# Moving the token factor of the second normalisation behind its matmuls, and an output bias into the residual tile

## What was changed

L1's norm no longer multiplies x2 by the token factor before the up-projection. Its squares go to a tile of their own; the mean becomes four products with the squares as stationary operand and one column of mean_w moving, so that it comes out as one number per token on the partitions (128x2). The factor r3 is computed on 128x2, and applied as the scale of the gelu and, for the value half, inside the quantisation factors. The high part of h3 is made by ScalarE straight from x2_new with the channel scale, the low part by VectorE as one fused operation for each chunk. In the gate stage ScalarE adds f_alpha times out_b to x1, so residual_2 is two fused operations in place of four.

```diff
--- before.py
+++ after.py
@@ -201,9 +201,10 @@
         act_hi = sb("act_hi", [P, 3, T], F32R)
         act_lo = sb("act_lo", [P, 3, T], F32R)
         x2_new = sb("x2_new", [P, DC, T])
-        h3 = sb("h3", [P, DC, T])
+        sq3 = sb("sq3", [P, DC, T])
         h3_lo = sb("h3_lo", [P, DC, T], F32R)
-        y3 = sb("y3", [P, T])
+        y3 = sb("y3", [P, TT])
+        r3 = sb("r3", [P, TT])
         h3_hi = sb("h3_hi", [P, DC, T], F32R)
 
         x2 = sb("x2", [P, DC, T])
@@ -231,7 +232,7 @@
 
         n1_act, n1_pe, n1_dve = sem("n1_act", 3), sem("n1_pe"), sem("n1_dve", 6)
         n2_act, n2_pe, n2_dve, n2_hi = sem("n2_act", 3), sem("n2_pe"), sem("n2_dve", 7), sem("n2_hi")
-        n3_act, n3_pe, n3_dve, n3_hi = sem("n3_act", 3), sem("n3_pe"), sem("n3_dve", 7), sem("n3_hi")
+        n3_act, n3_pe, n3_dve, n3_hi, n3_lo = sem("n3_act", 3), sem("n3_pe"), sem("n3_dve", 4), sem("n3_hi", DC), sem("n3_lo", DC)
         n4_act, n4_pe, n4_dve = sem("n4_act", 2), sem("n4_pe", 2), sem("n4_dve", 5)
         q_mm, k_mm, v_mm = sem("q_mm"), sem("k_mm"), sem("v_mm", TT)
         qk_hi, qk_lo, v_ready = sem("qk_hi", 2), sem("qk_lo", 2), sem("v_ready", 2)
@@ -239,9 +240,9 @@
         max_t, max_row = sem("max_t"), sem("max_row")
         s_mm, s_exp, pv_mm = sem("s_mm", 16), sem("s_exp", 16), sem("pv_mm", 4)
         den_act, o_dve = sem("den_act", 4), sem("o_dve", 16)
-        wo_mm, x1_dve = sem("wo_mm"), sem("x1_dve", 2)
+        wo_mm, x1_dve, x1_bias = sem("wo_mm"), sem("x1_dve", 2), sem("x1_bias", DC)
         g_mm, g_silu, g_dve, g_hi, g_lo = (sem(n, FC) for n in ("g_mm", "g_silu", "g_dve", "g_hi", "g_lo"))
-        fo_mm, x2_dve = sem("fo_mm", FC), sem("x2_dve", 4)
+        fo_mm, x2_dve = sem("fo_mm", FC), sem("x2_dve", DC)
         u_mm, u_gelu, u_dve = sem("u_mm", 8), sem("u_gelu", 8), sem("u_dve", 8)
         q_dve, qT_mm, qT_dve = sem("q_dve", 14), sem("qT_mm", 2), sem("qT_dve", 2)
         d_mm, y_dve, yT_mm, x3_dve, x2_cp = sem("d_mm", TT), sem("y_dve", 2), sem("yT_mm"), sem("x3_dve"), sem("x2_cp")
@@ -355,7 +356,7 @@
                         load_res(a)
                     if f:
                         if f.follows():
-                            sp.wait_ge(n3_dve.sem, n3_dve.at(f, back=1))
+                            sp.wait_ge(n3_lo.sem, n3_lo.at(f, back=1))
                         sp.dma_start(par_f[:].rearrange("p k c -> p (k c)"),
                                      batch_of(cond_dram, f)[:, F_ALPHA * DC:(L1_SCALE + 1) * DC]).then_inc(par_f_dma.sem, 16)
                     if g:
@@ -610,16 +611,20 @@
                     mm.then_inc(fo_mm.sem, 1)
 
                 def norm_g(b):
+
                     pe.wait_ge(n3_act.sem, n3_act.at(b, 1))
-                    mean(bank[5][:, 0:T], h3[:]).then_inc(n3_pe.sem, 1)
+                    for t in range(TT):
+                        for c in range(DC):
+                            mm = pe.matmul(bank[5][:, t:t + 1], sq3[:, c, t * P:(t + 1) * P], mean_w[:, 0:1],
+                                           start=(c == 0), stop=(c == DC - 1))
+                    mm.then_inc(n3_pe.sem, 1)
 
                 def up(b, n):
                     t, c = n // UC, n % UC
                     if n == 0:
                         if starts(b):
                             pe.wait_ge(w_lo.sem, 20)
-                        pe.wait_ge(n3_dve.sem, n3_dve.at(b))
-                        pe.wait_ge(n3_hi.sem, n3_hi.at(b))
+                        pe.wait_ge(n3_lo.sem, n3_lo.at(b))
                         if b.follows():
                             pe.wait_ge(n4_dve.sem, n4_dve.at(b, 2, back=1))
                     if n == 1 and b.follows():
@@ -751,7 +756,7 @@
                                 scores(a, 4 * t + 4)
                                 scores(a, 4 * t + 5)
                             if t == 2 and f:
-                                pe.wait_ge(x2_dve.sem, x2_dve.at(f, DC))
+                                pe.wait_ge(x2_dve.sem, x2_dve.at(f))
                             attend(a, t)
                             if t < 3:
                                 scores(a, 4 * t + 6)
@@ -882,6 +887,13 @@
                         act.wait_ge(g_mm.sem, g_mm.at(b, back=1))
                     act.activation(h2_hi[:], h2[:], ACT.Copy).then_inc(n2_hi.sem, 1)
 
+                def bias_x1(b):
+
+                    act.wait_ge(n2_dve.sem, n2_dve.at(b, 4))
+                    act.wait_ge(par_f_dma.sem, par_f_dma.at(b))
+                    for c in range(DC):
+                        act.activation(x1[:, c, :], x1[:, c, :], ACT.Identity, bias=par_f[:, 1, c:c + 1]).then_inc(x1_bias.sem, 1)
+
                 def silu(b, c):
                     act.wait_ge(g_mm.sem, g_mm.at(b, c + 1))
                     if b.follows() or c > 1:
@@ -897,13 +909,16 @@
                 def square_g(b):
                     act.wait_ge(x2_dve.sem, x2_dve.at(b))
                     if b.follows():
-                        act.wait_ge(n3_hi.sem, n3_hi.at(b, back=1))
-                        act.wait_ge(n3_dve.sem, n3_dve.at(b, back=1))
-                    square(h3[:], x2_new[:], n3_act)
+                        act.wait_ge(n3_pe.sem, n3_pe.at(b, back=1))
+                    square(sq3[:], x2_new[:], n3_act)
 
                 def guess_g(b):
                     act.wait_ge(n3_pe.sem, n3_pe.at(b))
-                    guess(y3, 5, eps_rms, n3_act, b, 2)
+                    if b.follows():
+                        act.wait_ge(n3_dve.sem, n3_dve.at(b, back=1))
+                    act.activation(y3[:], bank[5][:, 0:TT], ACT.Ln, bias=eps_rms).then_inc(n3_act.sem, 1)
+                    act.wait_ge(n3_act.sem, n3_act.at(b, 2))
+                    act.activation(y3[:], y3[:], ACT.Exp, scale=-0.5).then_inc(n3_act.sem, 1)
 
                 def keep_x2(b):
                     act.wait_ge(x2_dve.sem, x2_dve.at(b))
@@ -912,16 +927,22 @@
                     act.activation(x2[:], x2_new[:], ACT.Copy).then_inc(x2_cp.sem, 1)
 
                 def hi_g(b):
-                    act.wait_ge(n3_dve.sem, n3_dve.at(b, 6))
+                    act.wait_ge(x2_dve.sem, x2_dve.at(b))
+                    act.wait_ge(par_f_dma.sem, par_f_dma.at(b))
                     if b.follows():
                         act.wait_ge(u_mm.sem, u_mm.at(b, back=1))
-                    act.activation(h3_hi[:], h3[:], ACT.Copy).then_inc(n3_hi.sem, 1)
+                    for c in range(DC):
+                        act.activation(h3_hi[:, c, :], x2_new[:, c, :], ACT.Copy, scale=par_f[:, 2, c:c + 1]).then_inc(n3_hi.sem, 1)
 
                 def gelu(b, n):
                     act.wait_ge(u_mm.sem, u_mm.at(b, n + 1))
                     if b.follows() or n > 1:
                         act.wait_ge(u_dve.sem, u_dve.at(b, n - 1))
-                    act.activation(gelu_g[:, n % 2, :], halves(7 - n % 2)[:, 1, :], ACT.Gelu).then_inc(u_gelu.sem, 1)
+                    if n == 0:
+                        act.wait_ge(n3_dve.sem, n3_dve.at(b))
+                    t = n // UC
+                    act.activation(gelu_g[:, n % 2, :], halves(7 - n % 2)[:, 1, :], ACT.Gelu, scale=r3[:, t:t + 1])\
+                        .then_inc(u_gelu.sem, 1)
 
                 def square_x(b):
                     act.wait_ge(n4_dve.sem, n4_dve.at(b, 2))
@@ -970,6 +991,8 @@
                             silu(f, c)
                         if nxt and c == 1:
                             square_a(nxt)
+                        if f and c == 2:
+                            bias_x1(f)
                         if f and c >= 1:
                             act_high(f, c - 1)
                         if starts(f) and c in RUN1:
@@ -1059,23 +1082,24 @@
 
             @block.vector
             def _(dve):
-                def newton(b, y, n, eps, count, k):
+                def newton(b, y, n, eps, count, k, to=None):
 
                     v = bank[n][:, 0:T]
                     dve.scalar_tensor_tensor(v, v, eps, y[:], ALU.add, ALU.mult).then_inc(count.sem, 1)
                     dve.wait_ge(count.sem, count.at(b, k + 1))
                     dve.tensor_tensor(v, v, y[:], ALU.mult).then_inc(count.sem, 1)
                     dve.wait_ge(count.sem, count.at(b, k + 2))
-                    dve.scalar_tensor_tensor(y[:], v, 3.0, y[:], ALU.subtract, ALU.mult).then_inc(count.sem, 1)
+                    to = y[:] if to is None else to
+                    dve.scalar_tensor_tensor(to, v, 3.0, y[:], ALU.subtract, ALU.mult).then_inc(count.sem, 1)
                     dve.wait_ge(count.sem, count.at(b, k + 3))
 
                 def wide(y):
-                    return y[:].rearrange("p (o t) -> p o t", o=1).broadcast_to([P, DC, T])
+                    return y.rearrange("p (o t) -> p o t", o=1).broadcast_to([P, DC, T])
 
                 def norm_a(b):
                     dve.wait_ge(n1_act.sem, n1_act.at(b))
-                    newton(b, y1, 4, EPS_RMS, n1_dve, 0)
-                    dve.tensor_tensor(h1[:], x_in[:], wide(y1), ALU.mult).then_inc(n1_dve.sem, 1)
```

(54 more changed lines are left out.)

## The program it belongs to

```python
# L0: adaptive RMS norm, 16-head attention, adaptive RMS norm, SwiGLU; L1: RMS norm, GEGLU, quantised product;
# L2: a low-rank adapter with weights made from cond; L3: layer norm. x is 16 batches x 256 tokens x 256.
x = x + a_alpha * attention(ada_rmsnorm(x, cond, gamma, beta), W_q, W_k, W_v, W_o)                 # x1
x = x + f_alpha * (silu(h @ gate_w.T) * (h @ hidden_w.T) @ out_w.T + out_b)                        # x2

def L1(x, cond, norm_w, up_w, down_w):                                                             # x is x2
    scale = cond @ norm_w.T + 1.0                       # one number per batch and channel
    ms = mean(x * x, axis=-1, keepdims=True)            # one number per token
    h = x * (scale[:, None, :] * rsqrt(ms + 1e-6))
    val, gate = split(h @ up_w.T, 2, axis=-1)
    h = val * gelu(gate)
    s = 127.0 / clip(max(abs(h), axis=-1, keepdims=True), 1e-5, None)
    hq = clip(round(h * s), -128.0, 127.0) / s
    return hq @ ternary(down_w).T + x
```

## Where the time went without the edit

| | us |
|---|---|
| time, median of 3 runs (lowest, highest) | 1131.21 (1127.77, 1132.63) |
| time of the profiled execution | 1130.57 |
| its span, first to last instruction | 1128.8 |
| TensorE matmul busy | 1009.6 (89%) |
| VectorE busy | 792.7 (70%) |
| ScalarE busy | 533.0 (47%) |
| GpSimd busy | 200.0 (18%) |
| mean granted TensorE clock, share of full | 0.953 |
| VectorE x_new L1173 and L1177, mean of one | 0.539 and 0.612 |
| VectorE update of a 128x256 newton step, mean of one | 0.424 to 0.432 |
| VectorE operation on 128x1, mean of one | 0.143 to 0.195 |
| ScalarE Ln and Exp of 128x256, mean of one | 0.475 and 0.417 |
| ScalarE Copy 128x512 (h3_hi), act_hi 128x256 | 0.632, 0.410 |

### Its profile

One profiled execution on the slowest core, in us unless ns is written; L12 is line 12 of the kernel. 1 busy time (PEld: TensorE's weight loads), 2 busy tenths in 40 slices (PEclk: granted clock), 3 DMA queues, 4 the chain that ended last, 5 costly groups with the idle time before them and its releaser, 6 DMA issues.

```text
span 1128.8 us, 22238 instructions
## 1 busy us (share of the span) xinstructions
PE 1009.6 (89%) x7362; PEld 848.6 (75%) x7362; DVE 792.7 (70%) x1759; ACT 533.0 (47%) x1096; POOL 200.0 (18%) x250
## 2 busy tenths in 40 slices
PE   4586789999999999999999999999999999997964
PEld 3244559797988879796979888797969798886852
DVE  4545558777777777787777777777877777776552
ACT  3053363645455463636454554636364545535330
POOL 2411601021111212020211212120202111121210
PEclk9578999999999999999999999999999999999985
DMA  8974612040403021130404040211304040300000
GB/s 288 295 292 132 252 72 80 1 132 2 132 1 122 9 85 47 43 88 1 131 1 131 1 122 9 85 47 43 88 1 131 1 131 1 119 5 15 6 19 9
DMA packets 78049, 89.45 MB, mean 79 GB/s; under 512 B 18672, under 2 KB 64640, under 8 KB 75392
## 3 DMA queue, kind: packets, MB, share of 16 engines
q1 hardware_dynamic: 72368, 63.86, 18.8%
q0 software_dynamic: 2304, 16.78, 4.1%
q10 hardware_dynamic: 3344, 8.39, 2.1%
HBM read 63.14 MB, written 25.31 MB: 78 GB/s over the span
## 4 chain that ended last, share of the span: by engine, by line
PE 70%; DVE 14%; ACT 4%; DMA 4%; issue 4%; SPq 2%; POOL 1%; DVEq 0%; ACTq 0%; POOLq 0%
PE bank L634 16%; PE bank L593 16%; PE bank L554 7%; PE bank L607 6%; PE bank L499 5%; PE bank L538 5%; PE bank L564 4%; PE bank L572 3%; ACT h L813 2%; DVE x_new L1177 1%; PE bank L672 1%; DVE den_x L1127 1%; DVE den_x L1129 1%; DVE o_norm L1131 1%; PE bank L645 1%
## 5 line engine op out<-in xcount | busy, mean ns | idle before, releaser
L1096 DVE TENSOR_REDUCE neg_max<-bank 128x2 f32<-128x512 f32 x256 | 164.6, 682 | 18.8 <-PE bank L538 18.8
L456 POOL TENSOR_TENSOR act_lo<-act_f,act_hi 128x256 fp32r<-128x256 f32 x128 | 94.4, 738 | 418.0 <-ACT act_hi L895 416.9
L860 ACT ACTIVATE probs<-bank 128x512 f32<-128x512 f32 x256 | 138.6, 592 | 40.6 <-PE bank L554 38.8
L889 ACT ACTIVATE silu_g<-bank 128x256 f32<-128x256 f32 x128 | 49.1, 384 | 196.6 <-PE bank L593 196.4
L554 PE MATMUL bank<-q_stack,k_stack 128*128 128x256 f32 x512 | 108.6, 330 | 10.2 <-DMA q_stack<-few_rows 7.2
L554 PEld LDWEIGHTS bank<-q_stack,k_stack 128*128 128x128 f32 x512 | 77.0, 194 | 51.1 <-ACT probs L860 32.4
L634 PE MATMUL bank<-up_hi,h_hi 128*128 128x256 f32 x512 | 107.0, 290 | 0.9 <-DVE act_u L1199 0.6
L593 PE MATMUL bank<-h_hi,gh_hi 128*128 128x256 f32 x512 | 103.4, 283 | 4.6 <-DVE h_lo L1157 4.6
L593 PE MATMUL bank<-h_lo,gh_hi 128*128 128x256 f32 x512 | 103.5, 284 | 0.0
L593 PE MATMUL bank<-h_hi,gh_lo 128*128 128x256 f32 x512 | 102.4, 282 | 0.0
L634 PE MATMUL bank<-up_lo,h_hi 128*128 128x256 f32 x512 | 101.9, 280 | 0.0
(11 more groups left out here) (151 smaller groups left out, 2162.3 us busy)
## 6 DMA issues: line engine op xcount, KB each, us to landing
hyper<-w_hyper POOLq DMA_DIRECT2D x16, 1024.0 KB, 7.1
q_stack<-q_dram SPq DMA_DIRECT2D x96, 128.0 KB
k_stack<-k_dram SPq DMA_DIRECT2D x96, 128.0 KB
q_dram<-probs SPq DMA_DIRECT2D x16, 512.0 KB, 2.8
k_dram<-probs SPq DMA_DIRECT2D x16, 512.0 KB, 3.6
x_res<-xT SPq DMA_DIRECT2D x16, 256.0 KB, 2.8
out<-xc SPq DMA_DIRECT2D x16, 256.0 KB, 2.5
x_in<-xT SPq DMA_DIRECT2D x15, 256.0 KB, 2.8
```

Of the source, the lines that this page charges most:

```text
L456: pool.tensor_tensor(act_lo[:, c % 3, :], act_f[:, c % 2, :], act_hi[:, c % 3, :].bitcast(F32), ALU.subtract).then_inc(g_lo.sem, 1)
L860: act.activation(probs[:, h % SLOTS], halves(h % 2), ACT.Exp, scale=float(H / D) ** 0.5).then_inc(s_exp.sem, 1)
L1096: dve.tensor_reduce(neg_max[:, qt, :, pair:pair + 1].rearrange("p a o -> p (a o)"), halves(n % 3), AX_X, ALU.max, negate=True).then_inc(ma ...
```

## Measured

Run time stayed within half a per cent, down by 0.47%.

The changed kernel takes 1125.75 us, median of 20 runs (1118.66 to 1135.91), against 1131.2 us (1126.58 to 1134.12, 20 runs) for the kernel before. The ratio is 0.9953, with a 95% interval of 0.9939 to 0.9967: a gain of about 5.3 us (3.7 to 6.9), which is half a per cent and clear of zero. The profiled execution of the changed kernel took 1123.06 us, its span is 1121.3 us.

A forecast was written before the change was run, and what follows sets the result against it. The prediction took TensorE to bound the round, busy 67.27 of 70 us. About 3 us from 14 rounds plus 2.2 from the last made 5 us, from 1131.2 to about 1126 us, range 1119 to 1132.

The forecast's parts named there:

- over 3: Attention stage: the change takes over 3 us of VectorE time a round, though TensorE barely waits for it there.
- 0.2 us a round, 3 us in all: Steady rounds: net gain of about 0.2 us a round, 3 us over 14 rounds.
- The removed wait at the mean: Steady attention stage: the mean waits 0.21 us for the square, and dropping two additions removes that.
- the shorter Ln and Exp: Steady attention stage, ScalarE: Ln and Exp on two columns save about 0.4 us, of which 0.3 counts as gained.
- the high part in two pieces: Steady attention stage, score groups held back by ScalarE's exponentials: the split high part gives about 0.2 us back.
- The mean's eight narrow products: Mean on TensorE: 8 narrow products at 0.12 us each replace 4 instructions of about 0.8 us; up to 0.2 lost.
- 2.2 of 2.6 us back: Last round with f: waits of 0.78 us before the mean and 1.84 before the adapter's second product; 2.2 expected back.
- the additions to x1: Gate stage, ScalarE: two bias additions of 0.4 us each fall in its idle time.
- The way to the other side: Narrow products cost twice 0.12 us and bias additions delay act_hi: 1 us a round, about 1142 us; slower by over 0.5%: 0.08.

## Looking back

### Why the prediction came out right, and which of its terms did not

The prediction was 1126 us (1119 to 1132), and 1125.75 us was measured. The total is right; of its terms some were off, one was missing, and they made up for each other. It wanted 3 us from the rounds and 2.2 from the last; the trace has 2.1 in the first round with a batch f, 1.5 in the thirteen steady ones and 3.0 in the last, and the first and the last of these figures depend on a clock that came out differently from execution to execution. That the sum came out this close is luck.

**The main cause.** What pays is the residual part: out_b goes into x1 beforehand, so four VectorE operations became two fused ones, and x2 is written in 0.88 us in place of 1.79. With that part alone the kernel took 1123.6 us against 1127.04 (ratio 0.996, 0.9941 to 0.9978). With the token factor moved and x2 in four operations it took 1129.86 us (ratio 1.0018, 1.0001 to 1.0036). So the residual part brings the gain that can be told from noise, and the larger edit, the moved factor, is worth nothing by itself. Nor is it worth anything on top: the thirteen steady rounds take 802.17 us with the residual part alone and 804.87 with both. VectorE lost 40 us of busy time (2.5 us a round, where the prediction said over 3), and TensorE had been waiting for almost none of it.

**Steady rounds: "0.2 us a round, 3 us in all".** The trace has 0.12 us a round and 1.5 us in thirteen. Term by term:

- The removed wait at the mean, priced at 0.21 us, was too low: the residual part alone shortened the attention stage by 0.31 us and the round by 0.32 (806.38 to 802.17 us in thirteen). The wait in the trace is counted from the end of the product before it. Counted from start to start the mean came 1.25 us behind the product group before it, and comes 0.88 us behind now, so it moved by 0.37 us. (The lines stand below the list.)
- The 0.3 us counted for the shorter Ln and Exp were not there: with this saving in, and the high part of h3 taken out from among the exponentials as well, the stage was no shorter than with the residual part alone (15.46 and 15.47 us).
- For the high part in two pieces 0.2 us was counted; moving all of it behind the exponentials gave back 0.11 us.
- The mean's eight narrow products were given 0.96 us, against 0.8 before. They take 0.81 us from their start to the next scores, against 0.78 for the four wide ones, so this term was 0.03 us and not up to 0.2.

The product of L1's down-projection that starts last before the mean, and the mean, in the kernel before and then in the changed one (start us, us):
```profile
576.74 1.05 PE L652 MATMUL bank<-down,q_T 128*128 128x256 bf16 x8
577.99 1.13 PE L499 MATMUL bank<-h,mean_w 128*128 128x256 f32 x4 [0.21 <-ACT h L813]
...
572.86 1.05 PE L657 MATMUL bank<-down,q_T 128*128 128x256 bf16 x8
573.74 0.95 PE L618 MATMUL bank<-mean_w,sq 128*128 128x1 f32 x8
```

**A cost that was left out.** Gelu reads its scale from a tile now, and takes 474 ns in place of 384. There are eight in a round; with a constant scale one took 383 ns, and the steady up stage 11.72 us in place of 11.83, so 0.1 us a round of it reaches TensorE, 1.4 us in thirteen (804.87 to 803.50). The Trainium skill, in ScalarE: Activation LUTs, under What ACT_TABLE_LOAD costs, says that each pointer operand of one number per partition adds about 93 ns to an activation; the 90 ns measured here agree. The prediction gave gelu's scale no price. With the high part's 0.1 us a round it makes up about the 2.7 us that the moved factor costs in the thirteen steady rounds on top of the residual part.

**Last round: "2.2 of 2.6 us back".** The two waits went from 0.78 to none and from 1.84 to 0.58 us, so 2.0 us, near the forecast. The trace gains 3.5 us between the last SwiGLU product and the up stage, because the clock stayed at full there: before, the granted clock was 0.53 and 0.50 from 1078 to 1084 us, behind waits of 0.88, 1.84 and 0.97 us, and the two mean groups took 1.90 and 2.08 us where the changed kernel's took 1.13. This extra isn't sure. Four kernels were profiled with the short wait of 0.58 us. In the changed one and in that with x2 still in four operations the clock stayed at full, and the stretch took 11.46 and 12.16 us; with the high part moved it fell behind the last wait (12.19), and with only gelu's scale changed it fell early, both groups took 2.08 us and the stretch 14.79, against 14.95 before. On the other side the additions to x1, forecast as free at 0.4 us each, take 0.50 us each and come with a loss of 0.5 us in the last gate stage (19.63 to 20.12 us; 20.15 with the residual part alone, 19.58 without it). No row-maximum products stand between the gate products there; that this is why the additions cost something was not tested. In the steady gate stage they are free, as forecast: 23.98 us after, 23.97 before.

**The missing term: the first round with a batch f.** There the two additions to x2 took 6.88 us instead of 0.76, and TensorE waited 2.50 us at the mean. Both of their inputs lie in SBUF, and GpSimd was at its own subtractions. When GpSimd alone was made to wait until x2 was written, in the otherwise unchanged kernel, the additions took 1.24 us and the attention stage of that round 20.83 us in place of 24.12. The fused operation reads one input from PSUM, took 0.88 us for both chunks beside GpSimd's subtractions, and the wait is gone. A multiplication of the next batch shows the same: with both inputs in SBUF it took 3.97 us beside the four subtractions (with the residual part alone), and in the changed kernel, where one input comes from PSUM, 0.69 us in the same place:
```profile
136.08 0.69 DVE L1102 TENSOR_TENSOR h<-x_in,bank 128x512 f32<-128x512 f32 x1
```
The Trainium skill, in SBUF — State Buffer, under Who interferes with whom, says that a VectorE instruction with two SBUF inputs contends with a GpSimd instruction that reads SBUF, that the ports they share are an exclusive lock, and that issue order decides who blocks. The trace agrees that the addition was blocked and the form with PSUM was not. Two things differ: the addition was held over a run of four GpSimd instructions of 1.24 us each (6.05 us in all), and its own record starts 0.84 us before that of the first of them.

What the removed wait is worth in the whole is less sure than that it is gone. The round is 2.1 us shorter in this pair of traces (77.79 to 75.69). Over the seven kernels profiled it took 77.8 and 79.6 us in the two with the wait, and 74.4, 74.5, 75.7, 76.0 and 78.9 in the five without it. What sets these apart is in part the clock, which falls there behind a wait of 2.4 to 4.0 us for the DMA of the row maxima: its mean from 130 to 155 us was 0.73 in the longest of the five (the changed kernel with the high part moved), 0.86 in the changed kernel, 0.93 in that with the residual part alone, and 0.80 in the kernel before. The timed gain of the kernel with GpSimd held back, 2.8 us, is not clear of none (ratio 0.9949 to 1.0001).

**The way to the other side** named in the prediction was 1142 us, with narrow products at twice 0.12 us each and TensorE waiting for act_hi. The narrow ones took 0.10 us each, and the steady gate stage kept its length.

**What stays open.** The parts' timed effects, -4 and +2 permille, add to -2, and both together gave -4.7 (interval -6.1 to -3.3). The rest lies within what the intervals leave. From the start of the last up stage to the end the seven profiled kernels took 42.3 to 46.2 us, though the parts differ little there; the clock in the last stages differs from run to run, and no run here fixed it.

### What to carry to other kernels

Where one engine bounds a kernel, price an edit by the waits of that engine that it removes, each in the first, a steady and the last round by itself; a warm-up round can hold a wait that no steady round shows. Look there for one instruction far above its group's median (6.05 us against 0.42), as its mean among 32 hides it. An operand turned from a constant into a tile's column has a price on ScalarE, 90 ns an instruction here, and it counts where TensorE waits for that engine. And time the parts of an edit one by one: here the small part brought the gain, and the large one took some of it back in the steady rounds.

### What the runs showed of the hardware

- A VectorE addition with both inputs in SBUF took 6.05 us instead of 0.42 while GpSimd made two DMA issues and four subtractions; with the residual part alone the same work caught a multiplication (3.97 us in place of 0.69), and in the changed kernel one of the scale-and-add operations of the next batch (2.84 us in place of 0.41). Operations with one input from PSUM took their usual time beside GpSimd's subtractions (0.48 us the fused ones, 0.69 the multiplication).
- One fp32 product of a 128x128 stationary tile with a single moving column takes two TensorE instructions and 0.20 us at full clock (four in 0.81 us), where one of 256 columns takes 0.39 (two in 0.78 us): the narrow form is half as long, not 256 times shorter.
- Gelu on 128x256 took 474 ns with its scale from a tile, and 383 with a constant.
